# A fused recurrence, attention and feed-forward kernel: the first drive chunk moved to VectorE and GpSimd, the first attention normalised in halves

## The chip, the cores and the metric

One core of one Trainium2 chip. The metric is the device time of one execution in microseconds (us), median of three runs; a lower number is better. The profile is one further execution.

## What is computed

The input `x` is 8 batches of 128 tokens of 256 features. First a recurrence runs over the 128 tokens, with a state `q` (and `p`) of 8 x 256 numbers, one Runge-Kutta step of four slopes per token:

```python
def _derivative(q, p, drive, coupling, bias):
    i_couple = jnp.tanh(q) @ coupling.T
    dq = q - q ** 3 / 3.0 - p + drive + i_couple + bias
    dp = EPSILON * (q + ALPHA - BETA * p)
    return (dq, dp)
...
x = x + _L0_attn_ref(_L0_cond_ref(cond_2048, cond_2048, x, L0_cond_coupling, L0_cond_bias), L0_attn_qkv, L0_attn_o_proj, L0_attn_gamma, L0_attn_beta)
x = x + _L0_ffn_ref(_L0_cond2_ref(x, cond_2048, L0_cond2_Wq, L0_cond2_Wk, L0_cond2_Wv, L0_cond2_Wo), L0_ffn_w_gate_up, L0_ffn_w_down)
```

The trace of `q` over the tokens is the input of a causal attention, whose first act is a layer normalisation over the 256 features (mean, variance, gamma, beta), and whose output is added to that trace (the residual) and to `x`. A second attention over the features and a gated feed-forward network follow.

## The kernel before

Everything is one hand-ordered program: each engine has its own list of instructions, written out in one block per engine, and the lists wait for one another by semaphores (`wait_ge`). There is no planner. Nothing is moved past anything else on its engine. SyncE (SP) issues all DMAs.

**Before the loop.** The coupling matrix `ct` lands first. VectorE (DVE) finds its largest entry (`cmax`, line 737), a pair of tiny products on TensorE (PE) spreads a power of two derived from it over the partitions, and DVE makes the scaled constants from it: `unit` (line 755), `down_by` (756), `q0` and `q_thrice` (759 to 761), `bias_h` (762), `p1` (764), then the coupling matrix split into two halves of 16 bits, `c_hi` (766) and `c_lo` (769), then `q_high` and `p_high` (773), eight small memsets (810 to 813). GpSimd (POOL) makes eleven scaled identity matrices `diag` (line 442; in the trace under the name of the memory they share, `km`) and, once `c_lo` is there, doubled copies of both halves, `c2_hi` and `c2_lo` (445, also `km`). ScalarE (ACT) loads seven scale factors into registers (522; an eighth at 558), then makes the drive of the first 16 tokens from `xf` (526, in the trace `xn<-qtok`) and its high half `d_hi` (532, in the trace `resid`). DVE makes the low half `d_lo` (776). Only then can PE add the drive to the first slope.

**The loop** runs 128 steps, one after the other: four slopes each, in which PE sums the coupling products (1069) and the additions by scaled identities (1073) in PSUM, ACT takes the tanh (536) and squares (540, 544), DVE makes the low parts and cubes (`th_lo` 781, `curve` 823, `cube_hi` 784, `cubes` 789). The doubled halves are first needed by the second slope of step 1. Under it POOL prepares the drives of later chunks of 16 tokens (449 to 469) and the low halves of the feed-forward weights.

**The first attention** follows at once. PE transposes the trace into token order (1169), ACT copies it out in four pieces as `qtok` (626). DVE takes the statistics of the eight batches (883), aggregates them (886), adds epsilon (888); ACT takes the square root (632); DVE meanwhile makes constants for the second attention out of the identity (`sel8` 889, `same_t` 891, under the name `ext`, `of_rb` 892, `of_b` 894), then the reciprocal (896) and eight normalised batches `xn` (899). On POOL the residual additions run (508). PE folds two pairs of weight matrices (1177), transposes all eight `xn` (1191), makes two small products (1198, 1200), and then the 16-pass product `z` (1210), which waits for `spread_of` (914). The features leave PSUM by DVE (911) and ACT (641) in two halves; the `z` columns leave by 918 and 648; value products (1217), scores (1231), softmax follow. `x1` (957) is the first reader of the residual sums.

## Time and profile before

| | us |
|---|---|
| runs, median of 3 | 596.07 |
| lowest, highest | 595.36, 598.54 |
| the profiled execution, its own time | 595.3 |
| span of the profile | 593.5 |
| PE busy | 544.2 (92%) |
| DVE busy | 529.4 (89%) |
| ACT busy | 422.7 (71%) |
| POOL busy | 118.9 (20%) |

The span runs from the first to the last instruction; 1.8 us of the execution lie around it. Busy shares are averages over stages with different limits. The chain of work that ended last is 79% DVE and 16% PE. A start and a duration can overlap the next instruction's start, since instructions of one engine are pipelined by some 0.08 us.

### The profile page before, as it was taken

To read this page: it belongs to the slowest core of one execution; us is meant where nothing else is said; L and a number is where in the kernel's file an instruction comes from. 1 tells how busy PE (TensorE), PEld (TensorE's weight loads), DVE (VectorE), ACT (ScalarE), POOL (GpSimd) and SP (SyncE) were. 2 spreads that over 40 slices of the span, in tenths; PEclk is the share of its full clock that TensorE was granted. 3 is DMA by queue.
4 is the path that set the end of the run, shared out by engine and by line. 5 is a ranking of instruction groups with operands and counts; after the bars stand their busy time and mean duration, and the time that the engine had idled before them with its cause. 6 is when DMAs were issued, how large, how long until landed. Compare 5 with 4: busy or idle time off the path is not lost.

```text
span 593.5 us, 34446 instructions
## 1 busy us (share of the span) xinstructions
PE 544.2 (92%) x13399; PEld 490.3 (83%) x13399; DVE 529.4 (89%) x3821; ACT 422.7 (71%) x2785; POOL 118.9 (20%) x446
## 2 busy tenths in 40 slices
PE   3999999999999999999999999999999989998997
PEld 2888888888888888888888888888888875787897
DVE  6999999999999999999999999999999985846675
ACT  3777777777778777777787778777777763445563
POOL 7211121112212221222122212221111140000000
PEclk9999999999999999999999999999999999979999
DMA  5000000000000111100000000000000000000002
GB/s 168 22 23 22 22 22 23 22 22 22 23 23 22 39 39 40 40 4 6 4 4 4 4 4 6 4 4 4 4 4 6 5 2 1 1 0 2 1 1 71
DMA packets 6531, 10.95 MB, mean 18 GB/s; under 512 B 1744, under 2 KB 3040, under 8 KB 6368
## 3 DMA queue, kind: packets, MB, share of 16 engines
q1 hardware_dynamic: 6368, 8.76, 4.9%
q8 instruction: 105, 1.72, 1.2%
q14 instruction: 58, 0.48, 0.3%
HBM read 7.70 MB, written 1.05 MB: 15 GB/s over the span
## 4 chain that ended last, share of the span: by engine, by line
DVE 79%; PE 16%; issue 3%; ACT 1%; DMA 0%; ACTq 0%; DVEq 0%
DVE cubes L789 12%; DVE th_lo L781 10%; DVE p_sum L776 8%; DVE cube_hi L784 5%; DVE guess L776 5%; DVE r_q L776 5%; DVE p L807 4%; DVE psum L836 4%; DVE p_lo L776 4%; DVE p_guess L776 4%; DVE poly L833 3%; DVE trace L807 3%; DVE curve L823 2%; PE psum L1313 2%; PE psum L1314 2%
## 5 line engine op out<-in xcount | busy, mean ns | idle before, releaser
L1069 PE MATMUL psum<-hi,c_lo 128*128 128x8 f16 x2048 | 156.0, 171 | 2.7 <-DVE c_lo L769 2.7
L1069 PE MATMUL psum<-hi,c_hi 128*128 128x8 f16 x2048 | 155.8, 171 | 0.0
L1069 PE MATMUL psum<-th_lo,c_hi 128*128 128x8 f16 x2048 | 133.7, 173 | 0.3
L1069 PEld LDWEIGHTS psum<-hi,c_lo 128*128 128x128 f16 x2048 | 126.1, 106 | 2.8 <-DVE c_lo L769 2.8
L1073 PE MATMUL psum<-resid,km 128*128 128x16 f16 x1024 | 108.8, 183 | 21.0 <-DVE p_lo L776 4.2
L1073 PE MATMUL psum<-q,km 128*128 128x16 f16 x768 | 111.5, 190 | 12.5 <-DVE q_lo L776 0.4
L1069 PEld LDWEIGHTS psum<-hi,c_hi 128*128 128x128 f16 x2048 | 121.5, 104 | 0.0
L536 ACT ACTIVATE psum<-psum 128x16 f32<-128x16 f32 x512 | 85.9, 168 | 47.7 <-PE psum L1073 34.9
L1073 PE MATMUL psum<-p_hi,km 128*128 128x16 f16 x896 | 113.1, 182 | 0.0
L1073 PE MATMUL psum<-p_lo,km 128*128 128x16 f16 x896 | 113.1, 182 | 0.0
L1069 PEld LDWEIGHTS psum<-th_lo,c_hi 128*128 128x128 f16 x2048 | 94.6, 106 | 13.0 <-DVE th_lo L781 0.2
L491 POOL TENSOR_TENSOR back<-x_step,factor 128x16 f32<-128x16 f32 x127 | 28.7, 226 | 359.3 <-DVE factor L837 359.3
L1073 PE MATMUL psum<-cubes,km 128*128 128x16 f16 x512 | 99.3, 194 | 0.0
L1073 PEld LDWEIGHTS psum<-resid,km 128*128 128x128 f16 x1024 | 67.0, 105 | 31.6 <-DVE p_lo L776 27.2
L1073 PE MATMUL psum<-cube_hi,km 128*128 128x16 f16 x512 | 92.6, 181 | 0.0
L781 DVE TENSOR_TENSOR th_lo<-psum,hi 128x16 f16<-128x16 f32 x512 | 88.2, 172 | 0.2 <-ACT psum L536 0.2
L1073 PEld LDWEIGHTS psum<-q,km 128*128 128x128 f16 x768 | 66.9, 104 | 25.5 <-ACT q L552 23.5
L544 ACT ACTIVATE guess_square<-guess 128x16 f32<-128x16 f32 x255 | 55.2, 216 | 29.2 <-DVE guess L776 24.6
L1073 PEld LDWEIGHTS psum<-p_hi,km 128*128 128x128 f16 x896 | 73.9, 104 | 0.0
L540 ACT ACTIVATE addend<-psum 128x16 f32<-128x16 f32 x384 | 73.8, 192 | 0.0
L1073 PEld LDWEIGHTS psum<-p_lo,km 128*128 128x128 f16 x896 | 73.8, 104 | 0.0
L789 DVE TENSOR_TENSOR_SCAN cubes<-psum,addend 128x48 f16<-128x48 f32 x256 | 65.1, 254 | 0.0
(211 smaller groups left out, 1730.6 us busy)
## 6 DMA issues: line engine op xcount, KB each, us to landing
w_ffn<-in_w_gate_up_t SPq DMA_DIRECT2D x8, 256.0 KB, 2.8
w_ffn<-in_w_down_t SPq DMA_DIRECT2D x4, 256.0 KB, 2.8
xt<-in_x_tok SPq DMA_DIRECT2D x4, 256.0 KB, 3.0
hm<-in_cond_row SPq DMA_DIRECT2D x4, 256.0 KB, 3.8
out_y<-xt SPq DMA_DIRECT2D x8, 128.0 KB, 1.7
qtok<-in_x_feat SPq DMA_DIRECT2D x1, 896.0 KB, 4.7
ct<-in_coupling_t SPq DMA_DIRECT2D x1, 256.0 KB, 2.5
wqt<-in_wq_t SPq DMA_DIRECT2D x1, 256.0 KB, 5.1
```

The lines of the kernel that those rows point to most:

```text
L491: nc.gpsimd.tensor_tensor(back[:, :], x_step[:, :], q2, ALU.subtract).then_inc(back_ready, 1)
L536: nc.scalar.activation(th, of, ACT.Tanh, scale=(down_third, down, down, down_twice)[s]).then_inc(tanh_ready[s], 1)
L540: nc.scalar.activation((square[:, :], addend[:, 0, :, 0], addend[:, 0, :, 0], addend[:, 1, :, 0])[s], of, ACT.Square, scale=(by_cube0, by_ ...
L544: nc.scalar.activation(guess_square[:, i, :], of, ACT.Square, scale=(by_cube, by_guess)[i]).then_inc(guess_square_ready, 1)
L776: return stt(out=dst, in0=a, scalar=scalar, in1=b, op0=ALU.mult, op1=op1)
L781: nc.vector.tensor_tensor(th_lo[:, s % 2, :], th, hi[:, :], ALU.subtract).then_inc(lo_ready[s], 1)
L784: stt(out=cube_hi[:, i, :], in0=guess_square[:, i, :], scalar=HALF_H / SHORT_UNIT / (1, 3)[i], in1=of, op0=ALU.subtract, op1=ALU.mult).the ...
L789: nc.vector.tensor_tensor_scan(cubes[:, s - 1, :, :].rearrange("p n k -> p (n k)"), factor.rearrange("p n k -> p (n k)"), addend[:, s // 3 ...
L807: return stt(out=dst, in0=raw, scalar=unit[:, low:low + 1], in1=high[:, :], op0=ALU.max, op1=ALU.min)
L836: nc.vector.tensor_tensor(q_act, state[0], poly[:, :], ALU.subtract).then_inc(act_ready, 1)
L1069: return mm(state[s][:, m * B:(m + 1) * B], part[:, k, m * P:(m + 1) * P], moving[:, k * B:(k + 1) * B], start=start, stop=stop)
L1073: return mm(state[s], diag[:, which, :], moving, start=False, stop=stop)
```

## The change

It touches two places. **Ahead of the loop:** `bias_h` and ACT's drive work go; DVE makes steps 1 to 8 of the first drive chunk (two `tensor_scalar` instructions for the drive, one for `d_hi`, one `scalar_tensor_tensor` for `d_lo`) right behind `c_lo`; POOL makes steps 9 to 16 behind that (five instructions); ACT loads three registers first and four after its first three instructions of step 1; `c2_hi` stays on POOL but starts at `c_hi`; `c2_lo`, `q_high` and `p_high` go to DVE inside step 1; the memsets and the constants for the second attention go to the head of DVE's list. **First attention:** statistics, root, normalisation, transposes, feature copies and `z` are done in two halves of four batches; the second fold goes behind the first half's transposes; the residual additions on POOL wait for the whole normalisation.

```diff
@@ gpsimd
-            pool.wait_ge(c_split, 1)
-            for twice, once in ((c2_hi, c_hi), (c2_lo, c_lo)):
-                nc.gpsimd.tensor_scalar(twice, once[:, :, :], 2.0, None, ALU.mult).then_inc(c_twice, 1)
+            pool.wait_ge(cprep, 6)
+            nc.gpsimd.tensor_scalar(c2_hi, c_hi[:, :, :], 2.0, None, ALU.mult).then_inc(c_twice, 1)
...
             def driven(k, c):
-                steps, cols = slice(k * FIRST, (k + 1) * FIRST), slice(c * B, (c + 1) * B)
+                steps = slice(k * FIRST if k else FIRST // 2, (k + 1) * FIRST)
+                cols = slice(c * B, (c + 1) * B)
                 nc.gpsimd.tensor_scalar(drive[:, steps, cols], xf[:, steps, cols], bias_d[:, c:c + 1],
                                         unit[:, BY_HALF:BY_HALF + 1], ALU.add, ALU.mult).then_inc(drive_done, 1)
...
+            pool.wait_ge(first_in, 16)
+            pool.wait_ge(d_ready, 1)
+            driven(0, 0)
+            driven(0, 1)
+            drive_short(0, 1)
+            drive_high(0, 1)
+            drive_low(0, 1)
             pool.wait_ge(xf_in, 16)
...
+            pool.wait_ge(xn_done, B)
             pool.wait_ge(xt_in, 16 * HM_PARTS)
             for i in range(4):
                 pool.wait_ge(tq_copied, i + 1)
@@ scalar
-            for i, register in enumerate((down, down_third, down_twice, by_cube0, by_cube, by_cube3, by_guess)):
-                act.reg_load(register, down_by[0:1, i:i + 1].bitcast(U32))
+            for i in (1, 3, 4):
+                load(i)
...
-            act.wait_ge(unit_done, 1)
-            act.reg_load(by_half, unit[0:1, BY_HALF:BY_HALF + 1].bitcast(U32))
-            act.wait_ge(first_in, 16)
-            act.wait_ge(bias_h_done, 1)
-            driven(0, 0)
-            driven(0, 1)
-            driven_high(0, 0)
-            driven_high(0, 1)
             act.wait_ge(p_ready, 1)
             high_p(1, p1[:, :])
...
                 guess_squared(0, guessed)
+                if now == 1:
+                    for i in (0, 5, 6, 2):
+                        load(i)
...
+            deviation(0)
             act.wait_ge(folded, 1)
             nc.scalar.activation(wqk[:, :, :].rearrange("p c n -> p (c n)"), psum[:, 0, :],
                                  ACT.Copy).then_inc(folded_out, 1)
-            act.wait_ge(var_done, 1)
-            nc.scalar.activation(std[:, :], vare[:, :], ACT.Sqrt).then_inc(std_done, 1)
...
+            features_out(0)
+            deviation(1)
             act.wait_ge(folded, 2)
             nc.scalar.activation(wvo[:, :, :].rearrange("p c n -> p (c n)"), psum[:, 1, :],
                                  ACT.Copy).then_inc(folded_out, 1)
...
+            nc.scalar.activation(table_first[:, :], cscale[:, 0:1], ACT.Exp)
+            z_out(0)
+            features_out(1)
             act.wait_ge(folded, 3)
+            nc.scalar.activation(a2[:, :], psum[:, 1, 0:P], ACT.Copy, scale=DK ** -0.5).then_inc(folded_out, 1)
+            z_out(1)
@@ vector
+            for factor in (factor1[:, :, :], factor2, factor3):
+                nc.vector.memset(factor[:, :, 0], 0.0)
+                nc.vector.memset(factor[:, :, 1], 1.0)
+            for i in range(2):
+                nc.vector.memset(addend[:, i, :, 1], -(1.0 + i) * HALF_H / SHORT_UNIT).then_inc(factors_set, 1)
+            dve.wait_ge(consts, 1)
+            nc.vector.tensor_reduce(sel8[:, :], ident[:, :].rearrange("p (h t) -> p t h", t=DK), AX_X, ALU.add).then_inc(sel_done, 1)
+            dve.wait_ge(sel_done, 1)
+            nc.vector.tensor_copy(same_t[:, :, :], sel8[:, None, :].to_broadcast([P, HEADS, DK])).then_inc(same_done, 1)
+            nc.vector.tensor_reduce(of_rb[:, :], ident[:, :].rearrange("p (r t) -> p r t", t=DK), AX_X, ALU.add).then_inc(of_b_done, 1)
+            dve.wait_ge(of_b_done, 1)
+            nc.vector.tensor_reduce(of_b[:, :], of_rb[:, :].rearrange("p (r b) -> p b r", b=HB), AX_X, ALU.add).then_inc(of_b_done, 1)
             dve.wait_ge(ct_in, 16)
...
-            nc.vector.tensor_scalar(bias_h[:, :], bias_d[:, :], unit[:, BY_HALF:BY_HALF + 1], None,
-                                    ALU.mult).then_inc(bias_h_done, 1)
...
-            drive_low(0, 0)
-            drive_low(0, 1)
+            steps = slice(0, FIRST // 2)
+            dve.wait_ge(first_in, 16)
+            for c in range(NC):
+                cols = slice(c * B, (c + 1) * B)
+                nc.vector.tensor_scalar(drive[:, steps, cols], xf[:, steps, cols], bias_d[:, c:c + 1],
+                                        unit[:, BY_HALF:BY_HALF + 1], ALU.add, ALU.mult).then_inc(drive_done, 1)
             dve.wait_ge(p_hi_ready, 1)
             low_p(1)
+            dve.wait_ge(drive_done, 2)
+            nc.vector.tensor_scalar(d_hi[:, steps, :], drive[:, steps, :], 1.0 / SHORT_UNIT, None,
+                                    ALU.mult).then_inc(d_hi_done, 1)
+            dve.wait_ge(d_hi_done, 1)
+            axpy(d_lo[:, steps, :], drive[:, steps, :], 1.0 / SHORT_UNIT, d_hi[:, steps, :],
+                 ALU.subtract).then_inc(d_ready, 1)
...
                 axpy(r2_q[:, :], q3, -BACK / 3.0, q2).then_inc(r2_ready, 1)
+                if now == 1:
+                    nc.vector.tensor_scalar(c2_lo, c_lo[:, :, :], 2.0, None, ALU.mult).then_inc(c_twice, 1)
+                    for high, which in ((q_high, HIGH), (p_high, P_HIGH)):
+                        nc.vector.tensor_copy(high[:, :], unit[:, which:which + 1].to_broadcast([P, COLS]))
 
                 low_tanh(1, hi23, now)
...
+            def variance(i):
+                for b in range(i * HB, (i + 1) * HB):
+                    dve.wait_ge(stats_done, b + 1)
+                    nc.vector.bn_aggr(mv[:, b, :], stats[:, b, :]).then_inc(mv_done, 1)
+                dve.wait_ge(mv_done, (i + 1) * HB)
+                nc.vector.tensor_scalar(vare[:, i * HB:(i + 1) * HB], mv[:, i * HB:(i + 1) * HB, 1], LN_EPS, None,
+                                        ALU.add).then_inc(var_done, 1)
+
+            def normed(i):
+                dve.wait_ge(std_done, i + 1)
+                nc.vector.reciprocal(rstd[:, i * HB:(i + 1) * HB], std[:, i * HB:(i + 1) * HB]).then_inc(rstd_done, 1)
+                dve.wait_ge(rstd_done, i + 1)
+                for b in range(i * HB, (i + 1) * HB):
+                    nc.vector.tensor_scalar(xn[:, b, :], qtok[:, b, :], mv[:, b, 0:1], rstd[:, b:b + 1],
+                                            ALU.subtract, ALU.mult).then_inc(xn_done, 1)
...
+            for b in range(HB):
+                statistics(b)
+            variance(0)
+            statistics(HB)
+            statistics(HB + 1)
+            normed(0)
+            statistics(HB + 2)
+            statistics(HB + 3)
+            variance(1)
+            dve.wait_ge(w_split, SPLIT_STEPS)
+            dve.wait_ge(attn_in, 16 * 6)
+            features_out(0)
+            normed(1)
+            z_out(0)
+            features_out(1)
...
+            z_out(1)
@@ tensor
-                if (now - 1) % FIRST == 0:
+                if now == 1:
+                    pe.wait_ge(d_ready, 1)
+                elif (now - 1) % FIRST == 0 or now == FIRST // 2 + 1:
                     pe.wait_ge(d_ready, 2 * ((now - 1) // FIRST) + 2)
...
             fold(0, wqt, wkt)
+            features(0)
             pe.wait_ge(tq_copied, 2)
             fold(1, wvt, wo_sb)
             pe.wait_ge(tq_copied, 4)
+            pe.wait_ge(folded_out, 1)
+            pe.wait_ge(xnt_act, 1)
+            pe.wait_ge(xnt_dve, 1)
+            z_products(0, 0)
+            z_products(0, 1)
+            features(1)
+            pe.wait_ge(folded_out, 2)
             pe.wait_ge(w2_in, 16 * (3 + COPIES))
-            mm(psum[:, 2, 0:P], wq2[:, :], wk2[:, :], start=True, stop=True).then_inc(folded, 1)
+            mm(psum[:, 1, 0:P], wq2[:, :], wk2[:, :], start=True, stop=True).then_inc(folded, 1)
             pe.wait_ge(same_done, 1)
             mm(psum[:, 3, 0:P], same_t[:, :, :].rearrange("p h t -> p (h t)"), wo2_sb[:, :], start=True,
                stop=True).then_inc(spread_psum, 1)
...
             pe.wait_ge(folded_out, 3)
+            pe.wait_ge(xnt_act, 2)
+            pe.wait_ge(xnt_dve, 2)
+            z_products(1, 0)
             pe.wait_ge(spread_of_done, 1)
+            z_products(1, 1)
```

In the new functions `deviation(i)`, `variance(i)`, `normed(i)`, `features(i)`, `features_out(i)` and `z_out(i)` stand the instructions of before for four batches each; `z_products(i, m)` is a quarter of `z`. `same_t`, `sel8`, `of_rb` and `of_b` themselves are unchanged.

## Rows read from the trace of the kernel before

**Rows 1.** Busy time by stretch: PE, PEld, DVE, ACT, POOL, then clock, DMA.

```profile
12.42:481.55 469.13, 437.34 (x12762) 400.86 (x12759) 450.11 (x3571) 364.56 (x2647) 103.27 (x405) 1.00 0.06 16
```

**Rows 2.** The chain that ended last, up to the loop: start, duration, what.

```profile
0.73 2.48 DMA ct<-in_coupling_t
...
6.48 0.48 ACTq L522
...
8.84 0.28 ACTq L558
```

**Rows 3.** Timeline of DVE ahead of the loop and in step 1: start, duration.

```profile
6.44 0.23 DVE L759 TENSOR_SCALAR q<-cf,unit 128x16 f32<-128x16 f32 x1
...
6.99 0.29 DVE L764 TENSOR_SCALAR p<-cf,unit 128x16 f32<-128x16 f32 x1
...
7.18 0.56 DVE L766 TENSOR_SCALAR c_hi<-ct,unit 128x512 f16<-128x512 f32 x1
...
7.78 0.75 DVE L769 SCALAR_TENSOR_TENSOR c_lo<-ct,unit,c_hi 128x512 f16<-128x512 f32 x1
...
10.30 0.72 DVE L776 SCALAR_TENSOR_TENSOR resid<-xn,resid 128x128 f16<-128x128 f32 x2 [1.34 <-ACT resid L532]
10.95 0.16 DVE L776 SCALAR_TENSOR_TENSOR p_lo<-p,p_hi 128x16 f16<-128x16 f32 x1
...
11.12 0.47 DVE L823 TENSOR_SCALAR curve<-square 128x16 f32<-128x16 f32 x1
```

**Rows 4.** Timeline of PE in step 1: the drive's first addition, the second slope's last.

```profile
11.26 0.20 PE L1073 MATMUL psum<-resid,km 128*128 128x16 f16 x2 [2.29 <-DVE p_lo L776]
...
12.73 0.21 PE L1073 MATMUL psum<-cubes,km 128*128 128x16 f16 x1
```

**Rows 5.** Timeline of DVE in the first attention.

```profile
483.33 3.11 DVE L883 BATCH_NORM_STATS2 stats<-qtok 128x6 f32<-128x256 f32 x8 [1.84 <-ACT qtok L626]
...
487.12 0.37 DVE L889 TENSOR_REDUCE sel<-ident 128x8 f32<-128x128 f32 x1
...
488.82 0.19 DVE L896 RECIPROCAL rstd<-std 128x8 f32<-128x8 f32 x1
489.05 2.67 DVE L899 TENSOR_SCALAR xn<-qtok,mv,rstd 128x256 f32<-128x256 f32 x8
```

**Rows 6.** The chain that ended last, in the first attention.

```profile
487.53 0.96 DVE ext L891
...
494.03 7.11 PE psum L1210 x16
```

**Rows 7.** Timeline of POOL ahead of the loop, and its last residual addition.

```profile
2.23 0.52 POOL L442 TENSOR_SCALAR km<-ident 128x128 f16<-128x128 f32 x1
...
6.29 0.55 POOL L442 TENSOR_SCALAR km<-ident 128x128 f16<-128x128 f32 x1
...
7.54 0.58 POOL L442 TENSOR_SCALAR km<-ident 128x128 f16<-128x128 f32 x1
...
10.07 1.49 POOL L445 TENSOR_SCALAR km<-c_lo 128x512 f16<-128x512 f16 x1
...
487.12 1.29 POOL L508 TENSOR_TENSOR resid<-xt,qtok 128x512 f32<-128x512 f32 x1
```

**Rows 8.** Durations of one line on DVE: minimum, median, maximum in ns.

```profile
L823 DVE TENSOR_SCALAR curve<-square x128: 165/174/469, 11.1 to 477.9; 128x16 f32<-128x16 f32 x128
```

**Rows 9.** Timeline of PE and ACT in the first attention.

```profile
484.81 1.89 PE L1177 MATMUL psum<-wkt,wqt 128*128 128x256 f32 x8
...
489.52 2.70 PE L1191 MATMUL psum<-ident,xn 128*128 128x128 f32 x16 [1.08 <-DVE xn L899]
...
492.56 0.49 PE L1200 MATMUL psum<-wo_sb,ext 128*128 128x128 f32 x2
...
492.25 0.78 ACT L641 ACTIVATE w_ffn<-psum,bet,gam 128x512 f32<-128x512 f32 x1 [0.43 <-PE psum L1191]
```

**Rows 10.** PE alone by stretch: busy time, granted clock, DMA.

```profile
525.00:530.00 5.00, 5.00 (x23) 0.55 0.00 0
```

More of the change, by code:

```diff
@@ L136, in fhn_attention_ffn @@
         bias_d = sb("bias_d", [P, NC])
-        bias_h = sb("bias_h", [P, NC])
         xn = sb("xn", [P, B, N])
@@ L771, in _ @@
                 op1=ALU.subtract).then_inc(c_split, 1)
-            for high, which in ((q_high, HIGH), (p_high, P_HIGH)):
-                nc.vector.tensor_copy(high[:, :], unit[:, which:which + 1].to_broadcast([P, COLS]))
             def axpy(dst, a, scalar, b, op1=ALU.add):
@@ L878, in _, with statistics @@
             clipped(trace[:, T - 1, :], state[3], LOW, q_high).then_inc(clip_ready, 1)
-            for b in range(B):
+            def statistics(b):
                 dve.wait_ge(tq_copied, b // 2 + 1)
                 nc.vector.bn_stats(stats[:, b, :], qtok[:, b, :]).then_inc(stats_done, 1)
-            for b in range(B):
-                dve.wait_ge(stats_done, b + 1)
-                nc.vector.bn_aggr(mv[:, b, :], stats[:, b, :]).then_inc(mv_done, 1)
-            dve.wait_ge(mv_done, B)
-            nc.vector.tensor_scalar(vare[:, :], mv[:, :, 1], LN_EPS, None, ALU.add).then_inc(var_done, 1)
@@ L895, in _ @@
-            dve.wait_ge(std_done, 1)
-            nc.vector.reciprocal(rstd[:, :], std[:, :]).then_inc(rstd_done, 1)
-            dve.wait_ge(rstd_done, 1)
-            for b in range(B):
-                nc.vector.tensor_scalar(xn[:, b, :], qtok[:, b, :], mv[:, b, 0:1], rstd[:, b:b + 1],
-                                        ALU.subtract, ALU.mult).then_inc(xn_done, 1)
+            def variance(i):
[5 more added lines that the diff above has]
+                                        ALU.add).then_inc(var_done, 1)
@@ L905, in mask @@
                 nc.vector.tensor_scalar(km[:, b, :], km[:, b, :], NEG, 1.0, ALU.mult, ALU.mult).then_inc(km_done, 1)
-            dve.wait_ge(w_split, SPLIT_STEPS)
-            dve.wait_ge(attn_in, 16 * 6)
-            for i in range(2):
-                dve.wait_ge(xnt_psum, i + 1)
-                nc.vector.tensor_scalar(xnt[:, 0, i * HALF:(i + 1) * HALF], psum[:, 4 + i, :], gam[:, 0:1],
-                                        bet[:, 0:1], ALU.mult, ALU.add).then_inc(xnt_dve, 1)
             dve.wait_ge(spread_psum, 1)
@@ L915, in _ @@
                                     of_b[:, :, None].to_broadcast([P, HB, P]), ALU.mult).then_inc(spread_of_done, 1)
-            for i in range(2):
-                dve.wait_ge(z_psum, 2 * i + 1)
-                nc.vector.tensor_copy(z[:, 0, i * HALF:(i + 1) * HALF], psum[:, i, :]).then_inc(z_dve, 1)
+            z_out(1)
             dve.wait_ge(hm_in, 16 * HM_PARTS)
@@ L1184, in _, with features, z_products @@
             fold(0, wqt, wkt)
+            def features(i):
+                for b in range(i * HB, (i + 1) * HB):
+                    pe.wait_ge(xn_done, b + 1)
+                    for c in range(NC):
+                        last = nc.tensor.transpose(psum[:, 4 + 2 * c + i, (b % HB) * P:(b % HB + 1) * P],
+                                                   xn[:, b, c * P:(c + 1) * P], ident[:, :])
+                last.then_inc(xnt_psum, 1)
+            def z_products(i, m):
+                for k in range(NC):
+                    last = mm(psum[:, 2 * m + i, :], wqk[:, k, m * P:(m + 1) * P],
+                              xnt[:, k, i * HALF:(i + 1) * HALF], start=(k == 0), stop=(k == NC - 1))
+                last.then_inc(z_psum, 1)
+            features(0)
             pe.wait_ge(tq_copied, 2)
             fold(1, wvt, wo_sb)
[L1188 to L1196 removed]
+            pe.wait_ge(tq_copied, 4)
+            pe.wait_ge(folded_out, 1)
[5 more added lines that the diff above has]
+            pe.wait_ge(folded_out, 2)
             pe.wait_ge(w2_in, 16 * (3 + COPIES))
[L1198 removed]
+            mm(psum[:, 1, 0:P], wq2[:, :], wk2[:, :], start=True, stop=True).then_inc(folded, 1)
             pe.wait_ge(same_done, 1)
@@ L1201, in _ @@
                stop=True).then_inc(spread_psum, 1)
-            pe.wait_ge(tq_copied, 4)
             pe.wait_ge(folded_out, 3)
+            pe.wait_ge(xnt_act, 2)
+            pe.wait_ge(xnt_dve, 2)
+            z_products(1, 0)
             pe.wait_ge(spread_of_done, 1)
-            for i in range(2):
-                pe.wait_ge(xnt_act, i + 1)
-                for m in range(NC):
-                    for k in range(NC):
-                        last = mm(psum[:, 2 * m + i, :], wqk[:, k, m * P:(m + 1) * P],
-                                  xnt[:, k, i * HALF:(i + 1) * HALF], start=(k == 0), stop=(k == NC - 1))
-                    last.then_inc(z_psum, 1)
+            z_products(1, 1)
             def values(b):
```

80 lines of the change are left out of this document (29 added, 51 removed).

## The prediction

> **What bounds the kernel now.** I read the busy times by stretch first. The loop is 469 of the 593.5 us of the span, DVE is busy in 450 of them and the change adds nothing to steps 2 to 128 [rows 1]; so I look for the gain only in the 12 us ahead of the loop's second slope and in the 12 us between the loop and `z`. The chain of waits says what each of these two is made of.
>
> Ahead of the loop it runs from the landing of `ct` at 3.21 through DVE's constants to ACT's register loads: eight of them, from 6.48 to 9.12 [rows 2]. The reader is to see that ACT is then late with work that DVE or POOL could do: its drive and its `d_hi` follow, DVE's two `d_lo` start at 10.30 though DVE was done with `c_lo` at 8.53 [rows 3], and PE adds the drive at 11.26 [rows 4].
>
> In the first attention the chain is DVE's: statistics from 483.33, then from 487.12 to 488.82 the constants for the second attention, and only then the reciprocal and eight `xn`, to 491.72 [rows 5]. One instruction among the constants takes 0.96 us [rows 6]; it ends at 488.49, and POOL's last residual addition ends at 487.12 + 1.29 = 488.41 [rows 7]. It was held by POOL. `z` starts at 494.03 [rows 6], when everything for all eight batches is there.
>
> **A hold, seen twice.** The first `curve` takes 0.47 us and ends at 11.59 [rows 3]; the doubling of `c_lo` on POOL runs from 10.07 to 11.56 [rows 7]. Its median over the 128 steps is 0.174 [rows 8], and later steps have no such neighbour. So a DVE instruction with one input in SBUF and constants in the instruction waits for a running POOL instruction to end. This prices the new order.
>
> **Part 1, ahead of the loop.** ACT: three loads from 6.48 cost 0.48 + 2 x 0.31 = 1.1 us, where 0.31 is the mean of the other seven, (9.12 - 6.96) / 7 [rows 2]. `p_hi`, the first tanh and squares are then done at 8.0; the four other loads (1.24 us) end near 9.3, ahead of what needs them. ACT is off the path.
>
> DVE: eight memsets (below 0.1 us each) and the constants go to the front, where DVE waits for `ct` anyway. The constants cost 488.82 - 487.12 = 1.70 with the hold [rows 5], about 1.0 without. The identity is ready just before POOL's first `diag` instruction at 2.23 [rows 7], so they end at 3.1, or at 3.6 with a hold by one `diag` of 0.5. `ct` is there at 3.21: 0.1 late, at most 0.5. `bias_h` saves 0.13. `c_lo` then ends near 8.5, as before. Two drive instructions of 64 elements are of `p1`'s kind (0.29, two scalars read from memory) [rows 3]: 0.3 each, 0.2 apart. `d_hi` could start at 8.9.
>
> POOL doubles `c_hi` then: free at 7.54 + 0.58 = 8.12 [rows 7], 1.49 us long like `c_lo`'s doubling, so to 9.65. `d_hi` is of `curve`'s kind, and I let it be held to 9.65. The drive instructions have scalars in memory. `q0`, of that kind, ran from 6.44 in its plain 0.23 us [rows 3] inside a `diag` that ran from 6.29 to 6.84 [rows 7], so I do not hold them. `c_hi`, of the same kind but 512 wide, ended at 7.74 [rows 3], just over 0.2 behind the `diag` before the last, so the other answer is possible. The rule of the Trainium skill, page SBUF — State Buffer, section Who interferes with whom, is that `tensor_scalar` in a two-port mode and a GpSimd instruction exclude each other for the whole instruction, with scalars in memory or not; `q0`'s row disagrees, `curve`'s agrees. By the rule all three would wait for 9.65, part 1 would be worth 0.4 us less, and the time would be 593.7.
>
> So `d_lo` runs from 9.7 to 9.95 (half of 0.72, less the gap between its two) [rows 3], and PE adds the drive 0.15 later, at 10.1. Before, PE took from 11.26 to 12.73 + 0.21 = 12.94 to the end of the second slope, 1.68 us [rows 4]. That loses some 0.2 of `curve`'s hold and gains 0.6: on DVE `c2_lo` (512 elements of 16 bits; no row has it; between `curve`'s plain 0.17 [rows 8] and `c_hi`'s 0.56, I take 0.3) and two copies of 0.1 of queue time, and then PE's eight products that wait for `c2_lo` and cannot run ahead any more. Waiting behind `c2_lo` in DVE's list are the copies and `th_lo` of slope two, for which PE waits. POOL's five instructions of the second half chunk start when `d_lo` is done and run some 2 us, so `c2_lo` meets one of them: 0.3 more, between 0 and 0.7. Sum: 10.1 + 2.1 + 0.3 = 12.5 against 12.94, a gain of **0.45**. Ends: nothing held, `d_lo` from 9.2, 11.7, a gain of 1.25; or `c2_hi` starting only behind `c_lo`, all three instructions behind it, 13.3, a loss of 0.4. POOL's `x_step` and `back` of step 1 come some 2.6 us after `d_lo`; a step lasts 469.13 / 128 = 3.67 us [rows 1] and the guess that reads `back` stands near its end, so nothing waits.
>
> **Part 2, the first attention.** The trace's transposes and ACT's copies don't change. Statistics cost 3.11 / 8 = 0.39 a batch [rows 5]: four are done at 484.9, aggregates and root take about 1 us more (eight aggregates and the epsilon filled 486.44 to 487.12 before [rows 5]), to 485.9; DVE takes batches 5 and 6 meanwhile, to 486.1. From reciprocal to first `xn` is 0.23, an `xn` 2.67 / 8 = 0.33 [rows 5]: four are done at 487.7. The transposes end 492.22 - 491.72 = 0.5 behind the last `xn` [rows 5, 9], so at 488.2; the first fold ends at 484.81 + 1.89 = 486.7 [rows 9] and is not in the way. The second fold comes now, to 490.0; beside it the features leave PSUM (0.78 us on ACT [rows 9], DVE's after its remaining statistics, to 489.7). The first half of `z`, 7.11 / 2 = 3.55 [rows 6], runs from 490.0 to 493.5; under it DVE finishes the second `xn` half by 491.2. Then eight transposes (2.70 / 2 at most, some 1.0 without waits) to 494.5, both feature copies to 495.3, and on ACT the copy of `a2` (0.3) behind them. The two small products, 0.49 for one [rows 9], run beside. `z`'s second half starts at 495.65 and ends at 499.2 against 494.03 + 7.11 = 501.14: a gain of **1.9**. Ends: PE has 13.6 us to do from 484.8 (two folds 3.5, transposes 2.2, small products 0.9, `z` 7.0) and cannot be done before 498.4, a gain of 2.7; if a copy or root between the halves comes some 0.7 late, 1.2. POOL's additions start at 491.2 and take 4 x 1.29 = 5.2 us [rows 7], to 496.4; their first reader, `x1`, needs `z`, the scores and the softmax first, so `z`'s end at 499.2 already covers the delay, and nothing stands behind them on POOL. SP's list is not touched.
>
> **Sum.** 0.45 + 1.9 = 2.35. The profiled execution took 595.3, 0.8 below the median of 596.07. From the one 592.95, from the other 593.7; I take the middle, **593.3**.
>
> **The rivals.** One: *the port is free*; nothing in part 1 is held, gain 1.25 + 1.9 = 3.15, 592.5. For it: `q0`. Against: `curve` and the 0.96 us copy.
>
> Two: *two inputs hold as well.* POOL's 2 us of drive work in step 1 would hold not only instructions like `curve` but most of that step's additions on DVE, which have two inputs in SBUF. This is a rule of the same section of the Trainium skill: such an instruction waits for a GpSimd instruction that reads SBUF. Against it: `p_lo`, with two SBUF inputs, took its plain 0.16 us at 10.95 in the middle of POOL's doubling [rows 3, 7]. Price: 1.6 more than I forecast, total gain 0.7, 595.0.
>
> Three: *halving gains nothing*; the second half's chain (transposes, copies, `a2`) takes back what the first half's early start gives, and only the constants' removal is left: 1.2 + 0.45, 594.0. For it: between the halves I find PE idle for 1 us.
>
> Four, slower than before: *the clock falls.* PE now has its idle times in shorter pieces between short transposes, and in a later stage of this trace the clock fell to the lower level, a mean of 0.55 from 525 to 530, with PE busy throughout [rows 10]. Each us of work at 1.2 instead of 2.4 GHz costs another us; over 2.4 us of work so slowed, of the 7 of `z`, eats the gain; all of `z` at the low level gives 595.7 + 4.7 = 600.4. Against it: the clock is 1.00 through this stage now, with waits of 1 us.
>
> **How the numbers follow.** Forecast 0.52, rival one 0.2, two 0.08, three 0.14, four 0.06. What a measurement of this kernel can tell from no change is about 0.5%, 3 us: below 593.1 is faster. Of the forecast's own spread, some 1 us either way, 0.4 lies below, of rival one 0.85, of the others little: 0.4 for faster. Slower is rival four alone, 0.05; the rest, 0.55, is within 0.5%. The range goes from both upper ends, 595.3 - (1.25 + 2.7) = 591.4, to a little above rival two, 595.6.
>
> **What would show it.** In the profile after: `d_hi` on DVE at about 9 but over 0.6 us long, ending with POOL's `c2_hi` (right), or 0.2 long (rival one); in step 1 `c2_lo` longer than 0.4; `p_sum` and `poly` of step 1 at 0.17 (or longer: rival two); the last addition of slope two near 12.5; no constants between aggregates and reciprocal; `z` in two halves with about 2 us between them, the last one ending 1.9 us sooner behind the loop than now; clock 1.00 there. The prediction is wrong if `z` ends less than 1 us earlier relative to the loop's end, or if step 1 ends later than now.

## The result, and the profile after

The changed kernel took 591.46 us (median of 17 runs, 589.83 to 594.42) where the kernel before took 594.32 (17 runs, 592.41 to 598.54, the three known ones among them): a ratio of 0.9952, 95% interval 0.9931 to 0.9973. The forecast, 593.3 against the 596.07 known then, is a ratio of 0.9954. The profiled execution has a span of 588.2 us. One later execution of the changed kernel took 746.23 us; it counts in no median and no ratio of this document.

**Ahead of the loop.** DVE's timeline after; start, duration, what:

```profile
2.45 0.38 DVE L749 COPY ext<-sel 128x128 f32<-128x128 f32 x1
3.53 0.69 DVE L754 TENSOR_REDUCE cmax<-ct 128x1 f32<-128x512 f32 x1 [0.45 <-DMA ct<-in_coupling_t]
...
7.87 0.75 DVE L784 SCALAR_TENSOR_TENSOR c_lo<-ct,unit,c_hi 128x512 f16<-128x512 f32 x1
8.53 0.82 DVE L819 TENSOR_SCALAR xn<-qtok,bias_d,unit 128x64 f32<-128x64 f32 x2
9.28 0.16 DVE L789 SCALAR_TENSOR_TENSOR p_lo<-p,p_hi 128x16 f16<-128x16 f32 x1
9.39 0.65 DVE L824 TENSOR_SCALAR resid<-xn 128x128 f16<-128x128 f32 x1
10.07 0.29 DVE L789 SCALAR_TENSOR_TENSOR resid<-xn,resid 128x128 f16<-128x128 f32 x1
10.37 0.17 DVE L834 TENSOR_SCALAR curve<-square 128x16 f32<-128x16 f32 x1
...
11.10 0.24 DVE L789 SCALAR_TENSOR_TENSOR q_lo<-q_thrice,q 128x16 f16<-128x16 f32 x1
11.35 0.28 DVE L854 TENSOR_SCALAR km<-c_lo 128x512 f16<-128x512 f16 x1
```

POOL's timeline after, ahead of the loop and in the attention:

```profile
8.19 1.78 POOL L442 TENSOR_SCALAR km<-c_hi 128x512 f16<-128x512 f16 x1
10.55 0.77 POOL L447 TENSOR_SCALAR xn<-qtok,bias_d,unit 128x64 f32<-128x64 f32 x2 [0.59 <-DVE resid L789]
...
490.82 4.94 POOL L514 TENSOR_TENSOR resid<-xt,qtok 128x512 f32<-128x512 f32 x4 [9.75 <-DVE xn L914]
```

PE's timeline after: the drive's first addition, the last addition of the second slope, then the attention:

```profile
10.47 0.20 PE L1105 MATMUL psum<-resid,km 128*128 128x16 f16 x2 [1.42 <-DVE resid L789]
...
12.18 0.21 PE L1105 MATMUL psum<-cubes,km 128*128 128x16 f16 x1
...
484.78 2.08 PE L1211 MATMUL psum<-wkt,wqt 128*128 128x256 f32 x8
486.70 1.13 PE L1224 MATMUL psum<-ident,xn 128*128 128x128 f32 x8
...
489.39 3.66 PE L1230 MATMUL psum<-w_ffn,wqk 128*128 128x512 f32 x8
...
494.96 3.70 PE L1230 MATMUL psum<-w_ffn,wqk 128*128 128x512 f32 x8 [0.20 <-ACT a L653]
498.50 1.89 PE L1260 MATMUL psum<-wvo,w_ffn 128*128 128x256 f32 x8
```

The reader is to see three things. `d_hi` (line 824, `resid<-xn`) takes 0.65 us and ends at 10.04, with POOL's doubling of `c_hi` (8.19 + 1.78 = 9.97). The drive's addition stands at 10.47 where it stood at 11.26, and the second slope's last one at 12.18 where it stood at 12.73 [rows 4]. `ct` landed 0.3 later in this execution (`cmax` waited to 3.53; in all other profiles it starts between 3.39 and 3.55, in that of before at 3.23). That cost the change nothing: in the five kernels with this start and POOL's doubling, `cmax` starts between 3.39 and 3.53 and the last addition stands at 12.16 to 12.18 each time, with the doubling starting at 8.16 to 8.19. In the five kernels with the start of before, the last addition follows `cmax`, by 9.42 to 9.50.

**In the attention**, the halves in DVE's timeline after:

```profile
481.01 0.23 DVE L813 SCALAR_TENSOR_TENSOR trace<-psum,unit,q_high 128x16 f32<-128x16 f32 x1 [0.29 <-PE psum L1105]
483.09 1.61 DVE L899 BATCH_NORM_STATS2 stats<-qtok 128x6 f32<-128x256 f32 x4 [1.84 <-ACT qtok L621]
...
485.01 0.17 DVE L906 TENSOR_SCALAR vare<-mv 128x4 f32<-128x4 f32 x1
...
485.75 0.17 DVE L911 RECIPROCAL rstd<-std 128x4 f32<-128x4 f32 x1
485.96 1.38 DVE L914 TENSOR_SCALAR xn<-qtok,mv,rstd 128x256 f32<-128x256 f32 x4
```

The first line writes the loop's last state into the trace; I call it the last clip, and count the stage from it to the first value product, which PE takes right behind `z`. Before, that was 481.26 to 500.98, 19.72 us; after, 481.01 to 498.50, 17.49. The gain of the stage is 2.23, and value products start 2.48 earlier in all, of which 0.25 is left of the loop's earlier start. In a second profile of the same changed kernel (below) the value products start at 499.20, 1.78 earlier than before; why the two differ comes out in the experiments.

**Why the two spans differ by 5.3 and not by 2.5.** PE alone by stretch, kernel before (busy time, granted clock, DMA):

```profile
511.00:560.00 49.00, 46.90 (x244) 0.90 0.00 1
526.00:532.00 6.00, 6.00 (x22) 0.50 0.00 0
546.00:549.00 3.00, 3.00 (x12) 0.50 0.00 0
```

and after:

```profile
511.00:560.00 49.00, 47.34 (x268) 0.97 0.01 1
523.00:526.00 3.00, 3.00 (x13) 0.50 0.00 0
546.00:549.00 3.00, 3.00 (x15) 1.00 0.00 0
```

Behind `z`, PE ran at 1.2 GHz for some 10 us in the profiled execution of before and for some 3 in that of after; PE was busy throughout in each of these stretches. From the first value product to the end of the span it is 92.5 against 89.7 us. Nothing shows that this is the change's doing: runs of one and the same kernel differ in the same way, and the time of every kernel here goes with that clock. One plain comparison leaves it out. Each run lists its mean granted clock. Among runs at 0.991 the median is 595.91 before (27 runs beside the experiments) and 593.50 after (7); among runs at 0.997 it is 593.99 (25) and 591.44 (6). At the same clock the change is worth **2.4 to 2.6 us**, near the 2.48 of the value products.

### The profile page after: what moved, and what is told of

It is laid out like the page before. It is cut to its first block, busy times and chain, and to the rows that moved or that the text cites. A ratio compares the mean times of both kernels' runs of the same rounds, so it can differ in the third digit from the quotient of the medians.

```text
span 588.2 us, 34452 instructions
## 1 busy us (share of the span) xinstructions
PE 540.8 (92%) x13399; PEld 488.5 (83%) x13399; DVE 530.1 (90%) x3825; ACT 421.5 (72%) x2782; POOL 119.6 (20%) x450
## 3 DMA queue, kind: packets, MB, share of 16 engines
HBM read 7.70 MB, written 1.05 MB: 15 GB/s over the span
## 4 chain that ended last, share of the span: by engine, by line
DVE 79%; PE 16%; issue 3%; ACT 1%; DMA 0%; DVEq 0%
DVE cubes L802 12%; DVE th_lo L794 10%; DVE p_sum L789 8%; DVE cube_hi L797 6%; DVE guess L789 5%; DVE r_q L789 5%; DVE p L813 4%; DVE psum L847 4%; DVE p_lo L789 4%; DVE p_guess L789 4%; DVE trace L813 3%; DVE poly L844 3%; DVE curve L834 2%; PE psum L1356 2%; PE psum L1358 2%
```

## The experiments

Profiled executions are compared by three marks: the last addition of the second slope less the start of `cmax`; the last clip to the first value product ("the stage"); and the first fold's busy time on PE, for a reason that the runs themselves brought up. Beside the fold stands "clock up": how long behind the last clip the trace's list of granted clocks has its first entry, 1.00. What it means is told with the run without halves; until then, compare stages only between kernels in which it is alike.

| kernel | cmax to slope two | stage | first fold | clock up | ratio to before |
|---|---|---|---|---|---|
| before | 9.50 | 19.72 | 1.89 | 3.33 | |
| the change | 8.65 | 17.49 | 2.08 | 4.15 | 0.9952 [0.9931, 0.9973] |
| first part alone | 8.71 | 20.20 | 2.92 | 5.86 | 1.0007 [0.9987, 1.0027] |
| attention alone | 9.42 | 17.49 | 1.98 | 3.95 | 0.9954 [0.9932, 0.9976] |
| constants alone | 9.44 | 19.61 | 2.68 | 5.34 | 0.9972 [0.9951, 0.9993] |
| POOL's wait alone | 9.42 | 19.27 | 2.58 | 5.15 | 0.9985 [0.9966, 1.0004] |
| constants and wait | 9.47 | 18.61 | 1.91 | 3.80 | 0.9948 [0.9929, 0.9968] |
| change without the wait | 8.71 | 19.14 | 3.05 | 6.11 | 0.9947 [0.9927, 0.9967] |
| change without halves | 8.77 | 19.43 | 2.74 | 5.47 | 0.9965 [0.9947, 0.9983] |
| change, again | 8.69 | 18.40 | 3.15 | 6.31 | 0.9945 [0.9920, 0.9970] |
| doublings on ACT | 7.68 | 17.47 | 1.89 | 3.17 | 0.9945 [0.9921, 0.9968] |
| doublings on ACT, shorter second half | 7.71 | 16.6 | 2.68 | 5.35 | 0.9923 [0.9901, 0.9945] |
| the same, again | 7.66 | 17.11 | 3.17 | 6.33 | 0.9905 [0.9878, 0.9933] |

Intervals are some 0.4% wide, 2.5 us, so a part of the change can't be read from the ratio alone; the marks carry the weight.

**The first part alone**: the change of the loop's start, nothing in the attention.

```diff
-            driven(0, 0)
-            driven(0, 1)
-            driven_high(0, 0)
-            driven_high(0, 1)
...
+            for c in range(NC):
+                cols = slice(c * B, (c + 1) * B)
+                nc.vector.tensor_scalar(drive[:, steps, cols], xf[:, steps, cols], bias_d[:, c:c + 1],
+                                        unit[:, BY_HALF:BY_HALF + 1], ALU.add, ALU.mult).then_inc(drive_done, 1)
```

> Only the change ahead of the loop; the first attention is that of before, its constants included. My theory: all of the first part is in it, so the second slope of step 1 ends as in the changed kernel (last addition starts near 12.2 against 12.73), the value products start 19.7 us behind the last clip as before, and the time is 0.3 to 0.6 us less. Rival: the loop swallows it (its steps wander by some 0.3 us), nothing is left at the end of the loop, and the time does not differ.

The second slope ends 0.8 earlier behind `cmax`, as in the change. The time is the same as before's; its interval does not exclude the 0.3 to 0.6 us that were expected. In the profile, the 0.57 at the second slope (12.16 against 12.73) are 0.12 at the last clip (481.14 against 481.26): most is gone before the attention, as the rival had it. One profile would be little to go by, but there are five with either start (without the doublings on ACT). On average the state of the first token is written 0.72 earlier with the new start, and the last clip stands 0.41 earlier. What in the loop takes back the 0.3 is not shown. The rest is lost in the attention, whose code is that of before. Timeline of POOL and DVE in the attention of this kernel:

```profile
483.33 4.95 POOL L513 TENSOR_TENSOR resid<-xt,qtok 128x512 f32<-128x512 f32 x4 [2.13 <-ACT qtok L620]
...
487.11 1.20 DVE L885 TENSOR_SCALAR vare<-mv 128x8 f32<-128x8 f32 x1
```

The epsilon's addition `vare` runs in 0.17 to 0.19 us where it is not held. Here it ends at 488.31, with POOL's last residual addition (488.28): held. In the profile of before it stood at 487.02, just ahead of that addition's start at 487.12 [rows 7], and the copy behind it was held instead [rows 6]. The stage is longer by 0.48, but that is no price of the first part. `vare` starts 0.21 later behind the last clip than in before, in an execution whose clock rose later (5.86 against 3.33), and 0.1 us decides whether `vare` or the copy meets POOL's addition. So the first part alone shows no gain at the end, and these runs can't say that it is worth nothing.

**The attention alone**: the halves, the wait and the constants, the start as before.

```diff
+            for b in range(HB):
+                statistics(b)
+            variance(0)
+            statistics(HB)
+            statistics(HB + 1)
+            normed(0)
```

> Only the first attention in halves, with the constants made at the head of VectorE's list; the start of before. My theory: the value products start 17.5 us behind the last clip against 19.7, a gain of 2.2, and the second slope of step 1 ends as before (12.7), since the constants end before the coupling matrix lands. Rival: the constants at the head make the first maximum late, 0.3 to 0.5 us, and the gain is 1.8.

The stage is 17.49, exactly the change's, and the time has the change's ratio. So most of the measured gain is the second part's, as the forecast's sum had it (1.9 of 2.35).

**The constants alone, the wait alone, and both.**

```diff
+            pool.wait_ge(xn_done, B)
             pool.wait_ge(xt_in, 16 * HM_PARTS)
...
+            dve.wait_ge(consts, 1)
+            nc.vector.tensor_reduce(sel8[:, :], ident[:, :].rearrange("p (h t) -> p t h", t=DK), AX_X, ALU.add).then_inc(sel_done, 1)
...
             dve.wait_ge(ct_in, 16)
```

> Only the constants moved to the head of VectorE's list; normalisation in one piece, residual additions on GpSimd as before. Theory one, constants in the instruction are held and scalars in memory are not (q0 in the trace of before): the reciprocal comes right behind the root near 487.5, xn is not held, the value products start 18.4 us behind the last clip, a gain of 1.35. Theory two, every one-input instruction of VectorE in SBUF waits for the end of a GpSimd instruction: the first xn ends with GpSimd's last residual addition near 488.4, the gain is 0.6 to 0.7.

> The kernel before with that one wait added and nothing else. Theory of the hold: the copy same_t takes 0.23 instead of 0.96 us and epsilon 0.2, the value products start 19.0 us behind the last clip against 19.7. Rival: nothing of it was on the path, 19.7.

> The kernel before with the constants at the head of VectorE's list and that one wait. Theory: neither alone is worth much, both together take 1.35 us off (reciprocal right behind the root, nothing held), the value products start 18.4 us behind the last clip, and the halves are worth the other 0.9 us. Rival: the halves carry the gain, and this stays within 0.5 us of the kernel before.

Moving the constants alone gives the stage 0.11 against before, which neither theory had: `vare` is then next on DVE and is held for 1.21, to 488.72. But the clock rose at 5.34 here and at 3.33 in before. Against the first part alone, whose attention is that of before too and whose clock rose at 5.86, the constants give 0.59, near the 0.6 to 0.7 of theory two. With the wait as well the stage is 1.11 shorter than before's (1.35 expected), the clock rising at 3.80. Timeline of DVE with constants and wait moved:

```profile
487.28 0.17 DVE L896 TENSOR_SCALAR vare<-mv 128x8 f32<-128x8 f32 x1
...
487.77 0.20 DVE L898 RECIPROCAL rstd<-std 128x8 f32<-128x8 f32 x1 [0.32 <-ACT std L633]
488.01 2.67 DVE L901 TENSOR_SCALAR xn<-qtok,mv,rstd 128x256 f32<-128x256 f32 x8
```

The wait alone gives 0.45 against before (0.7 expected) and 0.93 against the first part alone; its clock rose at 5.15. Timeline of DVE with the wait alone:

```profile
487.25 0.37 DVE L890 TENSOR_REDUCE sel<-ident 128x8 f32<-128x128 f32 x1
...
487.65 0.23 DVE L892 COPY ext<-sel 128x128 f32<-128x128 f32 x1
...
488.30 0.20 DVE L897 RECIPROCAL rstd<-std 128x8 f32<-128x8 f32 x1
```

The copy `ext` takes 0.23 where it took 0.96 [rows 6], which shows that POOL's addition was what held it; from `sel` to the reciprocal it is 1.05 instead of 1.70 [rows 5]. Neither edit does the other's work: one takes the constants from the path, the other the hold. What each is worth alone depends on which instruction the hold falls on, so no single price is shown for it.

**The change without the wait.**

```diff
-            pool.wait_ge(xn_done, B)
```

> The changed kernel without the wait that keeps GpSimd's four residual additions (1.29 us each) behind the normalisation. Theory of the hold: they run beside it as before, the two epsilon instructions on VectorE (constant in the instruction) wait for the end of one of them, up to 1.2 us each, and the eight xn perhaps too; the value products start 18.5 to 19.5 us behind the last clip instead of 17.5. Rival: the wait is only caution, 17.5 stays.

The residual additions run from 483.15 to 488.15 again, and on DVE the first half is held. DVE in this kernel:

```profile
484.96 0.72 DVE L905 TENSOR_SCALAR vare<-mv 128x4 f32<-128x4 f32 x1
...
486.45 2.50 DVE L913 TENSOR_SCALAR xn<-qtok,mv,rstd 128x256 f32<-128x256 f32 x4
```

Four `xn` take 2.50 us beside POOL and 1.38 without; their scalars lie in memory. The stage is 19.14, against 18.40 in the second profile of the change, which has as long a fold (3.15 against 3.05) and as late a clock (6.31 against 6.11): the wait is worth 0.7 us of the stage. Behind the wait, the additions end at 490.82 + 4.94 = 495.76, under `z`'s second half. Its run times (five runs) are no longer than the change's, and with the interval above they can't tell 0.7 us.

**Both doublings on ACT.**

```diff
-            nc.gpsimd.tensor_scalar(c2_hi, c_hi[:, :, :], 2.0, None, ALU.mult).then_inc(c_twice, 1)
-                    nc.vector.tensor_scalar(c2_lo, c_lo[:, :, :], 2.0, None, ALU.mult).then_inc(c_twice, 1)
+                    for twice, once in ((c2_hi, c_hi), (c2_lo, c_lo)):
+                        nc.scalar.activation(twice, once[:, :, :], ACT.Copy, scale=2.0).then_inc(c_twice, 1)
```

> The changed kernel, but both doublings of the coupling matrix on ScalarE (which waits for nothing on GpSimd) and none on GpSimd or VectorE. Theory of the hold: d_hi on VectorE takes 0.2 instead of 0.65 us, the two drive instructions 0.3 each, d_lo starts near 9.3 instead of 10.07, the last addition of the second slope starts near 11.4 instead of 12.18, the time is 0.7 less than the changed kernel's. Rival: d_hi is long of itself or waits for its own drive, it stays at 0.6, and only the 0.4 us of c2_lo are gained.

DVE in this kernel, with POOL idle beside these instructions:

```profile
8.51 0.53 DVE L823 TENSOR_SCALAR xn<-qtok,bias_d,unit 128x64 f32<-128x64 f32 x2
9.07 0.23 DVE L828 TENSOR_SCALAR resid<-xn 128x128 f16<-128x128 f32 x1
9.33 0.29 DVE L793 SCALAR_TENSOR_TENSOR resid<-xn,resid 128x128 f16<-128x128 f32 x1
```

The same instructions took 0.82, 0.65 and 0.29 in the change. This prices the doubling beside them: 0.29 for the pair, 0.42 for `d_hi`, 0.7 in all. ACT makes each doubled half in 0.6 us. The second slope ends 7.68 behind `cmax`, another 0.97 earlier than in the change: the 0.7, and `c2_lo`'s 0.28, which is off DVE's path as well. Not all of it stays. The state of the first token is written at 13.99 against the change's 14.52, 0.53 earlier, because two of ACT's register loads now stand ahead of the next tanh: it starts at 11.86, 0.5 behind the end of the second slope, where in the change it started 0.04 behind. The run times (0.9945 against 0.9952) can't tell the 0.7 us that were expected.

**The change without halves, and the change again**, on one chip:

The edit, to the kernel with the first part alone:

```diff
+            pool.wait_ge(xn_done, B)
             pool.wait_ge(xt_in, 16 * HM_PARTS)
...
+            dve.wait_ge(consts, 1)
+            nc.vector.tensor_reduce(sel8[:, :], ident[:, :].rearrange("p (h t) -> p t h", t=DK), AX_X, ALU.add).then_inc(sel_done, 1)
...
             dve.wait_ge(ct_in, 16)
```

> The change with the halving alone undone: first drive chunk on VectorE and GpSimd, constants at the head of VectorE's list, residual additions behind the whole normalisation, but statistics, root, normalisation, transposes and z in one piece. Theory: the parts add. The second slope of step 1 ends like after's (8.65 to 8.7 behind cmax, its last addition at about 12.15); from the last clip to the first value product 18.6 to 18.7, as with the constants and the wait without the first part, so value products start at 499.4 to 499.7, some 1.1 behind after's and 1.4 ahead of before's; time some 0.9975 of before's, about 0.2% above the change's on the same chip. Rival: the halves' 1.1 us does not reach the end of the kernel (the clock of the stage behind z sets it): the two have the same time within 0.05%, wherever the value products start.

> The changed kernel once more, on one chip with the two others. Theory: value products near 498.5, time 0.9950 to 0.9960 of before's by the 2.5 us that the value products come earlier. In the profile, span less the start of the value products between 89 and 93, and this is higher the lower the mean granted clock between 511 and 560 is, as in the runs so far (1.00: 88.8; 0.97: about 90; 0.93: about 92; 0.90: about 92.7).

Medians are 592.99 without halves and 591.60 with them, 0.23% apart (0.2% expected). That speaks against the rival, no difference, but the intervals overlap, so the times alone don't settle it. The value products of both missed what was expected of them: they start at 500.39 and 499.20, 0.7 late or more. The reason is the first fold. Timeline of PE, ACT and DVE without halves:

```profile
484.72 2.74 PE L1178 MATMUL psum<-wkt,wqt 128*128 128x256 f32 x8
...
486.92 0.17 DVE L893 TENSOR_SCALAR vare<-mv 128x8 f32<-128x8 f32 x1
...
487.50 0.60 ACT L624 ACTIVATE wqk<-psum 128x512 f32<-128x512 f32 x1 [1.94 <-PE psum L1178]
...
487.99 0.20 ACT L627 ACTIVATE std<-vare 128x8 f32<-128x8 f32 x1
...
488.23 0.20 DVE L895 RECIPROCAL rstd<-std 128x8 f32<-128x8 f32 x1 [1.13 <-ACT std L627]
```

`vare` is done at 487.09, but the root `std` stands behind the copy of the fold in ACT's list, and DVE idles 1.13 us for it. The instructions of three lines in the change's second profile (duration in ns: minimum, median, maximum):

```profile
L1203 PEld LDWEIGHTS psum<-ident,trace x16: 187/226/226, 481.1 to 484.1; 128*128 128x128 f32 x16
L1211 PEld LDWEIGHTS psum<-wkt,wqt x8: 191/333/333, 484.4 to 487.1; 128*128 128x128 f32 x8
L1211 PE MATMUL psum<-wkt,wqt x8: 379/631/631, 484.6 to 487.3; 128*128 128x256 f32 x8
L1211 PEld LDWEIGHTS psum<-wo_sb,wvt x8: 190/190/192, 488.3 to 489.7; 128*128 128x128 f32 x8
L1224 PEld LDWEIGHTS psum<-ident,xn x16: 139/141/143, 487.3 to 494.2; 128*128 128x128 f32 x16
```

The weight loads of the first fold take 333 ns in the median, those of the second, of the same shape, 190. In the first profile of the change the first fold's median was 190 too. It is not the fold alone: the transposes ahead of it load in 226 ns, those behind it, of the same shape, in 141. In the long part of the fold a load starts every 0.43 us, in the short part every 0.215, half of that, as 1.2 GHz is half of 2.4.

The trace says the same. Its list of granted clocks has its first entry, 1.00, at 487.11 here, and the first short load of the fold starts at 487.13. In all 13 profiles the loads become short within one load of that first entry; ahead of it the list is empty, and a view prints 1.00 for a stretch without an entry (the 1.00 of [rows 1] is such a one). So PE came out of the loop at the lower clock, ran the transposes and mostly the head of the fold at it without a pause, and got the higher one 3.2 to 6.3 us behind the last clip. This is "clock up" in the table. The five profiles with a short fold (1.89 to 2.08) have it at 4.15 or before, the eight with a long one (2.58 to 3.17) at 5.15 or later, and the change itself had one of each. What decides the moment is not shown.

A long fold delays the copy `wqk` that `z` needs, and in the kernels without halves also `std`. With an early clock on both sides (3.80 and 4.15) the halves are worth 18.61 - 17.49 = 1.12; with a late one, which came 0.84 later in the change (5.47 and 6.31), 19.43 - 18.40 = 1.03. The expected 18.6 to 18.7 was a short fold's.

**The best version**: doublings on ACT, whose four late register loads are spread over its idle times; the small products are made at the end of the loop in other PSUM banks, their copy and `spread_of` ahead of the statistics, and the second half's features come between the two quarters of `z`'s first half.

```diff
+                if now == T:
+                    pe.wait_ge(same_done, 1)
+                    mm(psum[:, 6, 0:P], same_t[:, :, :].rearrange("p h t -> p (h t)"), wo2_sb[:, :], start=True,
+                       stop=True).then_inc(spread_psum, 1)
...
             z_products(0, 0)
+            features(1)
             z_products(0, 1)
-            features(1)
```

> The changed kernel with both doublings on ScalarE and its four late register loads spread over ScalarE's idle times; the two small products of the first attention in TensorE's waits of the last two steps of the loop, their copies in the waits behind it; the second half's transposes ahead of the second quarter of z, so that its feature copies lie under that quarter. Theory: step 2 begins 1.0 us earlier than in the changed kernel counted from the first maximum, the value products start 16.4 us behind the last clip, the two products cost the loop 0.3 us; 1.8 us less than the changed kernel in all. Rival: TensorE waits elsewhere in the attention, and under 1 us is gained.

> The version with both doublings on ScalarE and the shorter second half once more. Theory: value products near 496.6, 1.9 ahead of the change's, which all reaches the end: time 0.3% below the change's on the same chip, 0.992 to 0.9925 of before's. Rival: the gain ahead of the value products is lost behind them, in the clock, and the time is within 0.1% of the change's.

PE in the first of these two profiles:

```profile
488.86 1.88 PE L1240 MATMUL psum<-w_ffn,wqk 128*128 128x512 f32 x4
490.57 1.04 PE L1234 MATMUL psum<-ident,xn 128*128 128x128 f32 x8
491.45 5.32 PE L1240 MATMUL psum<-w_ffn,wqk 128*128 128x512 f32 x12
496.60 1.89 PE L1264 MATMUL psum<-wvo,w_ffn 128*128 128x256 f32 x8
```

Between the first and the last pass of `z` PE has no pause; in the change it did the small products and waited for `a` between the halves. Value products start at 496.60 and, in the second run, at 497.22: 1.9 and 2.0 ahead of the change's first and second profile. The 497.22 is 0.6 behind what was expected, with the clock up at 6.33, and the first profile's stage, 16.6, is 0.2 behind its 16.4. The second run gives 589.37 us against 591.60 for the change on the same chip, 0.38% less (0.3% expected), and ratios of 0.9905 and 0.9945. Their intervals overlap a little; among runs with a listed clock of 0.997 it is 589.13 (4 runs) against 591.60 (3). It beats both kernels, and the rival, a gain lost in the clock, falls.

## Why the prediction was right, and where not

**The whole.** Forecast: a gain of 2.35, from 596.07 (and the profile's 595.3) to 593.3. Found: 2.4 to 2.6 at the same clock, 2.48 at the value products of the first profile (1.78 in the second). The level came out 1.8 lower, 0.06 above the low end of the range, because 596.07 was the median of three runs only: in 17 runs the kernel before has 594.32. The sum came out, but terms of it did not, and that they stood against one another was luck.

**Part 1: two steps missed, and only one was on the path.** The term that was mis-sized is POOL's doubling. The sum had it to 9.65, 1.49 long as in [rows 7]; it ran from 8.19 to 9.97, 1.78 long, overlapping both `c_lo` and the pair of drive instructions; which of them lengthened it isn't told apart. `d_hi` ended with it, as forecast, so `d_lo` started at 10.07 instead of 9.7 and the drive's addition came at 10.47, not 10.1. The other is **"I do not hold them"**, said of the drive instructions after `q0`'s row [rows 3, 7]: the pair took 0.82 us, and without POOL's doubling it takes 0.53, so it was held. By itself that cost nothing here, since `d_hi` behind it waited for POOL in any case. By the rule of the Trainium skill, page SBUF — State Buffer, section Who interferes with whom, the pair would have waited for the doubling's end. It ended at 9.35, POOL at 9.97: the pair was lengthened, not held to the end. For `d_hi`, which ended with POOL, the rule and the trace agree. What gave the doubling's 0.3 back is **the 0.3 for `c2_lo` meeting POOL**: it took 0.28 in all, the plain 0.3, and the stretch from the drive's addition to the end of the second slope (12.39) took 1.92 where the sum had 2.4. In the end 12.39 against the forecast 12.5. And the sum carried this gain through the loop unchanged, where 0.25 of it was left at the last clip.

**Part 2: the step that fell short is the costing of POOL's additions at nothing.** It looked only for who waits for the late additions, found `z` long enough, and this held. It did not ask what the additions had been doing to DVE where they stood. All durations that the sum used (0.33 an `xn`, 1 us for aggregates and root) are unheld ones, and they are only had because the additions move: without the wait the first `xn` take 2.50 for 1.38 and `vare` 0.72 for 0.17, and the stage loses 0.7 us with the same fold. The hold had been read twice in the trace of before [rows 3, 6, 7], but not applied to this step. The size, 1.9, was near the measured 2.23: the halves are worth 1.1 of it, the constants with the wait the other 1.1, in profiles with an early clock. The forecast's first fold, 1.89 long, was such a profile's too; with the late clock of the second profile the stage is 0.91 longer, a term that the sum did not have. The second half of `z` started 13.95 us behind the last clip (494.96), where the forecast, by 495.65, had 14.39 behind the clip of before.

**The rivals.** One, a free port: against it are `d_hi`'s 0.65 and the pair's 0.82. Two, two inputs hold as well: mostly not. `p_lo` took 0.16 at 9.28 in the middle of POOL's doubling, and `poly` of step 1 0.18 at 10.57, inside POOL's drive pair; `q_lo` took 0.24 instead of 0.17, ending within 0.03 of that pair. The Trainium skill's rule for two inputs, same page and section, has `p_lo` wait for POOL, which the row doesn't show. Three, halving gains nothing: 1.0 to 1.1 by the stages above. Four, a lower clock: the granted clock was 1.00 through all of `z`. The low stretch ahead of it, in the transposes and the head of the fold, ended with the transposes in the profile of before; the low stretches behind `z` are there in both, at other places.

## What to carry to other kernels

Where one engine can hold another's instruction, cost a moved instruction twice: who waits for it in its new place, and what it was holding in the old one. A held instruction only passes the hold to the next of its kind, so clear the whole stretch at once: here the constants alone left `vare` held for 1.21 us, and with POOL's additions out of the way nothing was. And when single runs of one kernel differ by more than the gain looked for, compare at a mark in the middle of the trace and at equal granted clock before believing the end. A mark can move with the clock as well: look at the pace of equal instructions on either side of it.

## What was not expected of the hardware

- **The clock behind `z` sets most of the spread.** From the first value product to the end of the span the profiles give 88.8 us where the mean granted clock from 511 to 560 is 1.00, 89.5 to 90.7 at 0.97, 91.9 to 92.5 at 0.93, 92.5 to 92.9 at 0.90, and 95.2 at 0.83 (the one of the change without halves), whatever was changed ahead of it.
- **PE came out of the loop at the lower clock, and no view says so.** fp32 loads of 128 x 128 took 333 ns (226 in the transposes) until the first entry in the list of granted clocks and 190 (141) from then on, in all 13 profiles, though the views print 1.00 for both stretches. The entry came 3.2 to 6.3 us behind the last clip, in one kernel at 4.15 and at 6.31; a late one costs the first fold 0.7 to 1.3 us of PE time. The mean clock that each run lists does not contain this stretch.
- **ACT doubled a 128 x 512 half of 16 bits in 0.63 us, POOL in 1.49 to 1.78, DVE in 0.28.** The slowest engine also held its neighbour; giving the work to ACT removed the hold.
